# A 1x1 convolution in four 64x64 quadrants, with one result buffer, ahead of an involution

## The edit

Each convolution product is cut into four matmuls, one for each image `u` and each half `h` of a row (32 columns). Image `u` takes 64 rows of the array, and half `h` takes 64 columns of it and 64 output partitions; each image has a bank of its own. So `y3`, the taps and the tap mask are indexed by half row on partitions and by image in the free dimensions. One product now fills both banks of `pa`, so that each waits for the ReLUs of the one before, except that the second product of the first pair is written to two banks of `ps`. `CONV_AHEAD` goes from 5 to 3: three products stand ahead of the strips, five among them.

```diff
-        y3 = sb("y3", [128, H, W])
+        y3 = sb("y3", [128, 2, H, W // 2])
...
+        def alone(j, n):
+            return pair(j) == 0 and n == 1
+        def conv_banks(j, n):
+            return (ps[:, 2:4, :] if alone(j, n) else pa[:, :, :])[:, :, 0:ROWS_PER_CONV * W // 2]
...
-        CONV_AHEAD = 5
+        CONV_AHEAD = 3
...
             def relus(j, ns=range(NCONV)):
-                    src = pa[:, n % 2, :].rearrange("p (g w) -> p g w", w=WS)
-                    dst = y3[:, r0:r0 + ROWS_PER_CONV, :].rearrange("p h (b w) -> p (h b) w", w=WS)
+                    src = conv_banks(j, n).rearrange("p u (g w) -> p u g w", w=WS)
+                    dst = y3[:, :, r0:r0 + ROWS_PER_CONV, :].rearrange("p u h (b w) -> p u (h b) w", w=WS)
...
             def mask_taps(j, g, h):
...
-                    taps[0:K, g % 2, u, 0:nh, :].rearrange("p h (b w) -> p h b w", w=WS),
-                    ps[0:K, u, 0:nh * W].rearrange("p (h b w) -> p h b w", b=WB, w=WS),
+                    taps[0:K, g % 2, :, 0:nh, half_row],
+                    ps[0:K, h, 0:nh * W].rearrange("p (u h w) -> p u h w", u=2, w=W // 2),
...
                     if g == FIRST_ASKING:
+                        dve.wait_ge(s_y3, at(j, NCONV, NCONV))
                         router_keys(jn)
...
             def conv(j, n):
-                pe.wait_ge(s_y3, at(j, NCONV, n - 1))
+                pe.wait_ge(s_y3, at(j, NCONV, n - 1 if alone(j, n - 1) else n))
...
-                mm(pa[:, n % 2, :].rearrange("p (h b w) -> p b h w", b=WB, w=WS), w1_conv[:, :],
-                   xblk[:, :, r0:r0 + ROWS_PER_CONV, 1:WS + 1], start=True, stop=True).then_inc(s_conv, 1)
+                for h in range(2):
+                    for u in range(2):
+                        us, hs = slice(64 * u, 64 * u + 64), slice(64 * h, 64 * h + 64)
+                        last = mm(conv_banks(j, n)[hs, u, :].rearrange("p (h b w) -> p b h w", b=WB // 2, w=WS),
+                                  w1_conv[us, us], xblk[us, WB // 2 * h:WB // 2 * h + WB // 2, r0:r0 + ROWS_PER_CONV, 1:WS + 1],
+                                  start=True, stop=True)
+                last.then_inc(s_conv, 1)
...
                         for rh in range(3):
-                            for u in range(2):
-                                dst = ps[0:K, u, 0:nh * W].rearrange("p (h w) -> p h w", w=W)
-                                last = mm(dst[:, rh:nh:3, :], gen_w[us, rh, 0:K],
-                                          y3[us, HS * g + rh:HS * g + nh:3, :], start=True, stop=True)
+                            for h in range(2):
+                                dst = ps[0:K, h, 0:nh * W].rearrange("p (u h w) -> p u h w", u=2, w=W // 2)
+                                last = mm(dst[:, :, rh:nh:3, :], gen_w[hs, rh, 0:K],
+                                          y3[hs, :, HS * g + rh:HS * g + nh:3, :], start=True, stop=True)
...
                         if looped and k >= NG - NFILL:
+                            pe.wait_ge(s_y3, at(j, NCONV, NCONV))
                             fill(jn, 1, k - NG + NFILL, pa[:, 1, :])
...
                     if k == NSLOT + 1:
                         score(j, k - 2)
                         from_state(j, k - 3)
+                        output(j, k - 3)
                         if not is_last(j):
                             conv(nx, 1)
-                        output(j, k - 3)
-                        if not is_last(j):
-                            conv(nx, 2)
                     if k == NSLOT + 2:
                         from_state(j, k - 3)
                         output(j, k - 3)
                         if not is_last(j):
-                            conv(nx, 3)
-                            conv(nx, 4)
+                            conv(nx, 2)
```

More of the change, by code:

```diff
@@ L44, in _layout @@
     for name, n in (("ident", 128), ("cmask", 128), ("tri", 128), ("ones", 128), ("ymask", 64),
-                    ("tmask", HS * WS), ("sel", 3 * PR * PC), ("blocks", 128),
+                    ("tmask", HS * W // 2), ("sel", 3 * PR * PC), ("blocks", 128),
                     ("rep", 27), ("spread", 128), ("valid", 2 * COLS), ("digits", 7),
@@ L85, in small_constants @@
                     sel[rw * TAPS + (r - rh) % 3 * 3 + (s - rw) % 3, rh, r * PC + s] = 1
-    put("tmask", PR * PC, tm)
+    put("tmask", PR * PC, np.concatenate([tm, tm], axis=2))
     put("sel", 27, sel)
@@ L622, in relus @@
                     r0 = n * ROWS_PER_CONV
-                    src = pa[:, n % 2, :].rearrange("p (g w) -> p g w", w=WS)
-                    dst = y3[:, r0:r0 + ROWS_PER_CONV, :].rearrange("p h (b w) -> p (h b) w", w=WS)
+                    src = conv_banks(j, n).rearrange("p u (g w) -> p u g w", w=WS)
+                    dst = y3[:, :, r0:r0 + ROWS_PER_CONV, :].rearrange("p u h (b w) -> p u (h b) w", w=WS)
                     for rw in range(3):
-                        last = nc.scalar.activation(dst[:, :, rw:WS:3], src[:, :, rw:WS:3], ACT.Relu,
+                        last = nc.scalar.activation(dst[:, :, :, rw:WS:3], src[:, :, :, rw:WS:3], ACT.Relu,
                                                     bias=bn3[:, 1, rw:rw + 1], scale=bn3[:, 0, rw:rw + 1])
@@ L807, in normalise, with mask_taps @@
                                         ALU.mult).then_inc(s_norm, 1)
-            def mask_taps(j, g, u):
+            def mask_taps(j, g, h):
                 nh = rows(g)
                 K = (nh + 2) * PC
-                dve.wait_ge(s_gen, at(j, 2 * NG, 2 * g + u + 1))
+                dve.wait_ge(s_gen, at(j, 2 * NG, 2 * g + h + 1))
                 dve.wait_ge(s_app, at(j, NG, g - 1))
-                shape = [K, nh, WB, WS]
+                half_row = slice(W // 2 * h, W // 2 * h + W // 2)
                 nc.vector.tensor_tensor(
-                    taps[0:K, g % 2, u, 0:nh, :].rearrange("p h (b w) -> p h b w", w=WS),
-                    ps[0:K, u, 0:nh * W].rearrange("p (h b w) -> p h b w", b=WB, w=WS),
-                    const("tmask", K).rearrange("p (h w) -> p h w", w=WS)[:, 0:nh, :].unsqueeze(2).broadcast_to(shape),
+                    taps[0:K, g % 2, :, 0:nh, half_row],
+                    ps[0:K, h, 0:nh * W].rearrange("p (u h w) -> p u h w", u=2, w=W // 2),
+                    const("tmask", K).rearrange("p (h w) -> p h w", w=W // 2)[:, 0:nh, :].unsqueeze(1)
+                    .broadcast_to([K, 2, nh, W // 2]),
                     ALU.mult).then_inc(s_taps, 1)
@@ L1309, in involution @@
                         for rh in range(3):
-                            for u in range(2):
-                                us = slice(64 * u, 64 * u + 64)
-                                dst = ps[0:K, u, 0:nh * W].rearrange("p (h w) -> p h w", w=W)
-                                last = mm(dst[:, rh:nh:3, :], gen_w[us, rh, 0:K],
-                                          y3[us, HS * g + rh:HS * g + nh:3, :], start=True, stop=True)
+                            for h in range(2):
+                                hs = slice(64 * h, 64 * h + 64)
+                                dst = ps[0:K, h, 0:nh * W].rearrange("p (u h w) -> p u h w", u=2, w=W // 2)
+                                last = mm(dst[:, :, rh:nh:3, :], gen_w[hs, rh, 0:K],
+                                          y3[hs, :, HS * g + rh:HS * g + nh:3, :], start=True, stop=True)
                                 if rh == 2:
```

## The computation

```python
def _L0_tok_ref(x, conv1_w, conv1_b, bn_gamma, bn_beta, bn_mean, bn_var, conv2_w, conv2_b):
    ...
    y = jnp.einsum('oc,bchw->bohw', conv1_w, x) + conv1_b[None, :, None, None]
    y = (y - bn_mean[None, :, None, None]) * (bn_gamma[None, :, None, None] * jax.lax.rsqrt(bn_var + BN_EPS)[None, :, None, None]) + bn_beta[None, :, None, None]
    y = jax.nn.relu(y)
    wdyn = jnp.einsum('ok,bkhw->bohw', conv2_w, y) + conv2_b[None, :, None, None]
    patches = _unfold(x)
    out = jnp.einsum('bckhw,bkhw->bchw', patches, wdyn)
    return out.reshape(b, h * w, c)

h = _L0_tok_ref(x, ...)
h = concatenate([cls_tok, h])
h = h + _L0_attn_ref(_layernorm(h), W_Q, W_K, W_V)
h = h + _L0_ffn_ref(_layernorm(h), wr, br, w1, b1, w2, b2)
```

## The kernel as it stood

| What | Value |
|---|---|
| median of 3 runs | 680.95 us (680.65 to 685.5) |
| the profiled execution, its own time | 684.27 us |
| its span, and mean granted TensorE clock | 682.5 us, 0.934 of full |
| busy: PE / PEld / DVE / ACT / POOL | 83% / 65% / 75% / 50% / 53% |
| three ReLUs of a convolution product (timeline, strips) | 1.39 us |
| patch copy and strip copy on ScalarE (timeline, strips) | 0.60 and 0.45 us |
| square for the layer norm on ScalarE (timeline) | 1.06 us |

### One profiled run, no edit

How to read it: one execution, slowest core, us unless ns; L and a number is a source line. 1 busy time by engine, 2 the same in 40 slices (tenths; PEclk the granted TensorE clock), 3 DMA queues, 4 the chain that set the end, 5 groups by cost and what they waited for, 6 DMA issues and landing times. The chain is left out here.

```text
span 682.5 us, 21487 instructions
## 1 busy us (share of the span) xinstructions
PE 566.5 (83%) x8664; PEld 445.1 (65%) x8664; DVE 511.8 (75%) x1179; ACT 339.8 (50%) x652; POOL 362.7 (53%) x255
## 2 busy tenths in 40 slices
PE   3982399999887989899888989899879998873876
PEld 2662277757766778668666777668757777752655
DVE  1442788966888789866797789866798789867576
ACT  3742244466566633486456633485557523332244
POOL 0001674899138446899039346898039347878000
PEclk9997599999998999999797999999898999987589
DMA  6326111001171411002161411002260410000005
GB/s 194 145 70 128 22 64 63 2 2 60 59 134 62 96 34 64 2 12 69 48 125 63 95 34 64 2 12 70 62 110 2 94 33 3 2 2 1 1 2 124
DMA packets 77669, 38.09 MB, mean 56 GB/s; under 512 B 69382, under 2 KB 76166, under 8 KB 76294
## 3 DMA queue, kind: packets, MB, share of 16 engines
q1 hardware_dynamic: 77314, 36.02, 20.4%
q10 hardware_dynamic: 260, 0.72, 0.3%
HBM read 19.95 MB, written 16.78 MB: 54 GB/s over the span
## 5 line engine op out<-in xcount | busy, mean ns | idle before, releaser
L489 POOL TENSOR_TENSOR st<-st,half 128x16 f32<-128x16 f32 x32 | 96.7, 3021 | 19.6 <-DVE st L787 19.3
L516 POOL TENSOR_TENSOR qk<-terms 128x256 f32<-128x256 f32 x64 | 47.8, 746 | 103.2 <-DVE terms L979 103.2
L722 ACT ACTIVATE terms<-ps,b1t 128x512 f32<-128x512 f32 x128 | 80.5, 683 | 37.3 <-PE ps L1495 37.3
L484 POOL TENSOR_TENSOR xn<-X,st 128x1024 f32<-128x1024 f32 x23 | 43.8, 1905 | 94.9 <-DVE st L780 94.9
L677 ACT ACTIVATE V<-pa 128x256 f32<-128x256 f32 x61 | 23.5, 385 | 126.3 <-DVE terms L979 108.6
L1495 PE MATMUL ps<-xT,w1t 64*128 64x256 f32 x512 | 79.7, 435 | 0.0
L815 DVE TENSOR_TENSOR taps<-ps,cst 126x320 f32<-126x320 f32 (+1 forms) x104 | 45.5, 479 | 43.7 <-PE ps L1313 43.4
L1527 PE MATMUL pa<-w2t,terms 128*64 128x64 f32 x2048 | 78.3, 232 | 0.0
L1527 PEld LDWEIGHTS pa<-w2t,terms 128*64 128x64 f32 x2048 | 75.5, 148 | 0.0
L1352 PE MATMUL pa<-wproj,xT 64*128 64x192 f32 x488 | 57.6, 354 | 20.5 <-ACT V L677 18.7
L1352 PEld LDWEIGHTS pa<-wproj,xT 64*128 64x128 f32 x488 | 40.1, 190 | 26.4 <-issue 23.9
(11 more groups left out here) (178 smaller groups left out, 1248.1 us busy)
## 6 DMA issues: line engine op xcount, KB each, us to landing
X<-h_scratch SPq DMA_DIRECT2D x32, 256.0 KB, 4.9
out_dram<-yraw SPq DMA_DIRECT2D x32, 256.0 KB
h_scratch<-strip SPq DMA_DIRECT2D x48, 160.0 KB, 1.8
sq<-in_x_dram SPq DMA_DIRECT2D x7, 1024.0 KB, 5.0
yraw<-in_x_dram SPq DMA_DIRECT2D x1, 1024.0 KB, 6.9
cos_t<-in_position_tables_dram SPq DMA_DIRECT2D x1, 1024.0 KB, 5.4
sin_t<-in_position_tables_dram SPq DMA_DIRECT2D x1, 1024.0 KB, 7.5
cst<-in_small_constants_dram ACTq DMA_DIRECT2D x1, 695.5 KB
```

The costliest lines, as they stand in the source:

```text
L484: nc.gpsimd.tensor_tensor(quarter(xn, q), quarter(X, q), each_feature(stat(q, 1)), ALU.subtract).then_inc(s_cent, 1)
L489: nc.gpsimd.tensor_tensor(st[:, q, 4, :], st[:, q, 3, :], half[:, 0:2 * CQ], ALU.pow).then_inc(s_rstd, 1)
L516: nc.gpsimd.tensor_tensor(o[:, :, 0, :, :], a[:, :, 0, :, :], b[:, :, 0, :, :], ALU.subtract)
L722: nc.scalar.activation(hid[:, k % 2, h, :, :], ps[:, 2 * (k % 2):2 * (k % 2) + 2, 256 * h:256 * h + 256], ACT.Gelu_apprx_tanh, bias=b1t[:, ...
```

## Expected

The prediction took TensorE to set the pace where the change acts: 680.95 us less 3 us from three looped pairs and 2 us from the first involution gave 676 us, range 671 to 682.

## On the chip

The kernel needs nearly the same time, 0.42% less.

| | before | after |
|---|---|---|
| median | 680.80 us (20 runs) | 678.68 us (20 runs) |
| ratio of after to before | | 0.9958, 95% interval 0.9938 to 0.9978 |
| span of the profiled execution | 682.5 us | 678.0 us |
| busy: PE / DVE / ACT / POOL | 83% / 75% / 50% / 53% | 82% / 76% / 50% / 53% |

The change makes the kernel 0.4% faster: 0.0042 x 680.8 is 2.9 us, with 1.5 to 4.2 us by the interval; the two medians lie 2.1 us apart.

The account below looks back on a forecast made before the run.

Parts of the forecast that it names:

- The quadrants: Convolution product: four quadrants of 256 columns all run together, about 0.6 us instead of 1.14, 0.55 us saved.
- The row of sixteen: Sixteen 64x64 products with 64 columns took 0.46 us, under the 0.6 us needed two at a time; so four run together.
- The looped pairs: End of each retention and first strips of the next involution: net gain 1.0 us a pair, 3 us for three.
- strips start 1.5 us earlier: Looped pair: one product moves behind the second last output, two leave the head; strips start about 1.5 us earlier.
- strips 1 to 4 even: Looped involution: four strips with half products, 4 x 2.65 us, against 3.17 x 2 + 2.09 x 2, about even.
- a loss of 0.5 us by ScalarE: Strips with products: one buffer makes products wait for ReLUs, ScalarE is full, its 1.06 us square costs about 0.5 us more.
- TensorE sets the pace: End of each retention and first strips of the next involution: TensorE bounds the time, 3.17 us a strip with a product.
- The first involution: First involution, also bounded by TensorE: six strips save 0.5 us each, less 1 us of waiting, 2 us gained.
- less 1 us because the second product now waits for the first ReLU: First involution: the second product's wait for the first ReLU takes 1 us off the six strips' saving.
- The rival: Five strips with products, three pairs plus the first: single buffer alternates TensorE and ScalarE, 0.9 us each, about 690 us; over 1% slower 0.10.

## Afterwards

### Why the prediction was right in the total and wrong in two steps

The prediction was 676 us, in a range of 671 to 682, by 3 us from the three looped pairs and 2 us from the first involution. The kernel took 678.68 us, 0.9958 of before: by that ratio 2.9 us less instead of 5.

**The main cause of the outcome.** In each looped pair the router of the pair before starts 1.06 us earlier (its first instruction ends 33.63 us after the pair's first convolution product, instead of 34.69), and that is 3.2 us in three pairs. It starts earlier because GpSimd's chain of roots, products and sums starts 0.87 us earlier, where it was idle for 0.97 us before; most of the other 0.2 us is GpSimd's normalisation, 2.03 instead of 2.18 us. The chain starts earlier because the second last output of the retention is no longer held up by a convolution product, and two products have left its last steps: the last residual sum ends 7.45 us after the first product instead of 8.91. At full clock the involution ends 12.1 us after the router's first instruction, in the kernel before, with the new order alone and with the quadrants alone, while its time from strip 5 differs by 1 us among them. With an addition on GpSimd that moved this chain by 0.52 us, the involution's end moved by 0.40 to 0.47 us. For the 1.06 us both parts of the change are needed. With the new order alone, and products of 512 columns, GpSimd starts as early, but strip 8 comes 1.9 us later and the router's first instruction ends only 0.35 us earlier than before; that kernel took 0.9968 of before (0.9941 to 0.9996), which cannot be told from the 0.9958 of the whole change, so what the quadrants add to the order is shown in the stage and not in the time. With the quadrants alone, in the old order, each product waits for the ReLUs of the one before, the router starts 1.25 us later, and the kernel took 687.65 us, 1.0089 of before.

**The quadrants.** Predicted: all four run together, 0.6 us for a product. Measured: 0.67 us, and 0.47 us saved in a strip, where 0.55 was forecast. Right. The row of sixteen from which this was argued counts matmul instructions, two to a product, so eight products; the 0.6 us that it was compared with is the time of these.

**The looped pairs.** Predicted: strips start 1.5 us earlier, strips 1 to 4 even, a loss of 0.5 us by ScalarE, net 1.0 us. Measured: the second strip's tap products, the first that wait for VectorE, come 1.4 us earlier, and strips 1 to 4 lose 0.3 us. Strip 5 so comes 1.13 us earlier, and the forecast net is right in size. That the stage's end gained nearly the same, 1.06 us, is partly luck: the step "TensorE sets the pace" is wrong there, where the router waits for GpSimd, whose chain happened to move by about as much. With products of 512 columns in five strips, strip 5 comes 0.7 us later than before, and the involution still ends 0.3 us earlier at full clock.

**The first involution.** Predicted: 2 us gained. This is the step that failed in the sum. The six strips do save 0.47 us each, but the term "less 1 us because the second product now waits for the first ReLU" was far too small. From the first product to the tap products of strip 6, the profiled stage went from 22.4 to 22.8 us. The other traces with the same first involution took 22.3 and 23.2 us in the old form, and 22.2, 22.6 and 21.9 us in the new one, so there was next to no gain. In 2.16 us of waiting for the ReLUs TensorE is idle at the very start, and its clock stays at 1.2 GHz until 9.8 us after the first product, against 3.9 us before. With the wait filled by two spare copies of the product the stage took 20.1 us, and with the wait taken away 20.3 us. The wait is not needed, since this one product has banks of its own. In the two traces without the loss the second pair's first product came 123.1 us after the first pair's, and in the four with it 123.8 to 125.4 us. In the time of the kernel the 2 us are not resolved: these kernels took 677.85 and 678.07 us, and the gap to 678.68 is within the scatter.

**The rival.** TensorE and ScalarE taking turns in the strips, 690 us, did not come: strips with a product run at 2.70 us, where TensorE's own work is 2.09 + 0.6. It was real only where products stand in a row ahead of the strips: with the quadrants and five products there, each but the first waits 0.6 to 1.5 us for the ReLUs. The rival's price was also added up wrongly: five strips in each of four pairs at 0.9 us are 18 us, which on a forecast of 676 gives 694.

**What was not in the prediction.** With the quadrants alone two involutions had 3.4 us of half clock and took 1.5 us more than the third, which had none and did the same work. In the profiled executions half clock sums to 10.2 us in the three looped involutions both before and after, so it does not explain the gain. With the clock held in both kernels by constant products, the stages still differ by 1.1 us a pair. Each timed execution has a mean granted clock, and the time goes with it: the kernel before took 677.6 us at 0.949 (median of nine) and 683.9 us at 0.936 (of five). At the same mean clock the changed kernel is still the faster: 678.7 us at 0.938 (six) against 680.8 (seven), and 678.8 us at 0.941 (two) against 681.0 (seventeen). So the clock does not make the gain. What decides where the half clock falls stays open.

### What to carry to other kernels

When an engine is busy all through a stage, look for a second chain that ends with the stage before pricing the first one: here TensorE's strips were full, and 0.97 us for which GpSimd was idle at the head of its own chain were most of what the router gained, once the strips came early enough for it to use them. Splitting this product into quadrants took it from 1.14 to 0.67 us, but when it also costs the double buffer, it pays only between other work that covers the reader of its result. A needless wait was dear at this kernel's start, where TensorE's clock had not yet risen: 2.16 us of it put the rise off to 9.8 us after the first product.

### What the runs showed of the hardware

- A VectorE `tensor_scalar` on SBUF stood still beside GpSimd's instructions of 128x1024 elements (sums, products, normalisation): 128x64 elements took 1.41 us beside the sums and 0.25 us with GpSimd idle, and 128x16 elements took up to 1.93 us beside them and 0.17 us with GpSimd idle; each time it ended within 0.06 us of GpSimd's instruction. Beside the third root (128x16 elements, 2.91 us) it did not stand still: all 18 statistics of 128x16 elements that started during a root in the changed kernel's trace took 0.17 to 0.18 us. Reductions of 128x1024 elements beside GpSimd kept their 1.21 us. The Trainium skill, Advanced Engine Details and Errata, VectorE Performance Modes, says that GpSimd instructions and Vector instructions in a two-port mode block each other, as they share a port; the trace agrees for the instructions of 128x1024 elements and shows no blocking beside the root.
- After a gap of 2.16 us near its first product, TensorE's clock rose 9.8 us after that product (7.3 to 9.8 us in the four traces of this form), against 3.6 to 5.5 us in the three traces of the old form, with no such gap, 3.4 us with the gap filled by products and 6.4 us with the wait taken away.
- Ahead of the router's first question TensorE waits 1.8 to 1.9 us, and the clock then fell in all three pairs of the changed kernel, but only in two of three before and in two of three with the quadrants alone; with a wait of 0.78 us, or with the wait filled by products, it fell in no pair's involution.
